# First expert layer on its 320 kept rows per expert, routed through DRAM by indirect DMAs, and a rearranged start of the attention

## The chip, the cores and the metric

The kernel runs on one NeuronCore of a Trainium2 chip, as one launch. The metric is the device time of the whole program in microseconds; a profile of one execution shows what each engine did and when. The engines are PE (TensorE, matmuls), DVE (VectorE), ACT (ScalarE), POOL (GpSimd) and SP (SyncE, which here only starts DMAs).

## The reference

Two layers, each a cross attention and a mixture of experts, each with a residual and a layernorm ahead of it, over 1024 tokens of width 128 and a context of 6404 rows. The change is in the first layer. Its attention is a plain softmax attention over the whole context. Its experts keep at most `cap` = 320 tokens each, in order of the token number:

```python
logits = x @ wr.T
vals, idx = jax.lax.top_k(logits, TOP_K)            # 2 of 8 experts
gating = jax.nn.softmax(sparse, axis=-1)
cap = max(8, int(max(1, T * TOP_K // E) * CAP_FACTOR))   # 320
pos = jnp.cumsum(mask.astype(jnp.int32), axis=0) - 1
keep = mask & (pos < cap)
...
xg = x_pad[dispatch]                                # (8, 320, 128)
h = _gelu(jnp.einsum('ecd,edf->ecf', xg, w1) + b1[:, None, :])
y = jnp.einsum('ecf,efd->ecd', h, w2) + b2[:, None, :]
wy = y * g[..., None]
out = jax.ops.segment_sum(wy.reshape(-1, D), dispatch.reshape(-1), num_segments=T + 1)[:T]
```

The second layer's attention samples the context near each query; its experts take every token, weighted by the gate.

## The kernel before, in words

The program is written by hand for each engine: five instruction streams (`block.sync`, `gpsimd`, `scalar`, `vector`, `tensor`) that wait on semaphores. Each engine runs its own stream strictly in the order written, so that order is the schedule.

Products that need more than one pass's precision are split in three: each operand is rounded to a high part (`...h`, type fp32r) and the remainder is kept as a low part (`...l`), and `three` (L1386 to L1388) issues high x low, low x high and high x high into the same PSUM bank.

The order in time:

- **Beginning of the attention.** The layernorm of x, its transpose by PE into `lnT`, the folded query matmul (L1383) and ACT's `qT` (L577); DVE rounds it to `qTh` (L856) and subtracts to `qTl` (L858). PE makes 1044 projected window keys (L1394, for the second layer's attention) and values (L1451), which ACT (L586, `keyT`) and DVE (L903, `vst`) take out of PSUM. For the first half of the queries PE makes the raw scores (L1416) tile by tile, 2048 context columns at a time and a last group of 260, and DVE reduces each to a maximum (L868). The maxima are turned to a row (L1423), ACT writes that row (`nmrow`, L603), and one matmul spreads it. POOL meanwhile subtracts the low parts of the context (L482 columns, L487 rows).
- **The attention loop**, 102 steps of 128 context rows by 512 queries: scores, the shift by the maximum, two exponentials on ACT (L635, L636), the low part on POOL (L504), sums on DVE, the value matmuls.
- **Routing.** Residual, layernorm, transposes (L1369), router logits (L1521); DVE finds the two largest and their softmax (L967 to L990), PE counts for each expert how many tokens came before (L1528, L1530), and the count masks the gate at 320 (L995).
- **The first expert layer.** `experts(0)` runs every expert over all 1024 tokens in two halves: 16 steps of 4 chunks of 128 hidden units. Each chunk is three matmuls up, a gelu on ACT (`hraw`, L693), the split into `hh` (DVE, L1050) and `hl` (DVE for chunks 0 and 2, L1053; POOL for 1 and 3, L466), and three matmuls down. The gate is spread over the partitions (L1564) and multiplies the result, which is summed in `accT` (L1014, L1023). ACT rounds each expert's weights as it goes (L648), POOL subtracts the low parts (L440). At the end `accT` is transposed back (L1633) and added to the residual `xres` (L1030).
- **The second attention**, from its own layernorm on, with positions computed on DVE, stored and read back by DMA, hats on POOL and ACT, and a dense loop over 16 batches; and **the second expert layer**, `experts(1)`, of the same build as the first, with two up matrices.

SP's stream holds all loads in one queue: context and first-layer weights first, the second layer's weights when the memory they share is free (L374 to L380).

## Time and profile before

| | us |
|---|---|
| Median of 3 runs | 701.3 (699.87 to 701.97) |
| The profiled execution, time | 701.95 |
| The profiled execution, span | 700.1 |
| PE busy | 605.3 (86%) |
| DVE busy | 575.9 (82%) |
| POOL busy | 434.9 (62%) |
| ACT busy | 369.4 (53%) |
| Mean granted clock of PE | 0.849 of full |
| Chain that ended last | PE 48%, DVE 27%, POOL 10%, issue 9% |

The span is the time from the first instruction to the last; the time of the execution holds a little more. Busy shares are averages over stages with different limits: the attention and the expert layers are bound by PE and DVE, the second attention runs with PE at half its clock. PE's two clock levels are 1.2 and 2.4 GHz; a granted clock of 0.5 is the lower.

### The profile page before, as it was taken

The page shows a single profiled execution, that of the slowest core. Times are in us where ns is not written, and L with a number is a line of the kernel's source. Part 1 is how long each engine was busy: PE and PEld are TensorE (multiplying, and loading weights), DVE is VectorE, ACT ScalarE, POOL GpSimd, SP SyncE. Part 2 cuts the span into 40 slices and gives each one's busy share as a digit, 9 for nine tenths or more (in the row PEclk, how much of TensorE's full clock was granted, in tenths as well). Part 3 has the DMA queues.
Part 4 walks back from the last instruction along what each step waited for, and adds up shares of the span by engine and source line. Part 5 has one row for each costly group of instructions (what it writes and reads, how often), then busy time and mean ns, then how long its engine had stood idle before and what let it go on. Part 6 is the DMA issues. An engine that isn't in the chain of part 4 may idle for free.

```text
span 700.1 us, 10318 instructions
## 1 busy us (share of the span) xinstructions
PE 605.3 (86%) x3478; PEld 471.0 (67%) x3478; DVE 575.9 (82%) x937; ACT 369.4 (53%) x678; POOL 434.9 (62%) x283
## 2 busy tenths in 40 slices
PE   5679999999998799999952659898777999999996
PEld 3447888767786667777632658787666677777774
DVE  5977999788997779999968699999538488787876
ACT  2605555665876465655536568784125344344431
POOL 0758777776997356677502299799505466676653
PEclk9959999999999599999965555555677899999999
DMA  8901000000003300000705100101000000000001
GB/s 329 298 1 32 1 1 0 1 1 0 1 0 112 129 1 1 0 1 0 241 0 37 37 14 26 37 28 40 27 3 1 1 0 1 1 1 1 0 0 31
DMA packets 35079, 25.21 MB, mean 36 GB/s; under 512 B 18653, under 2 KB 27530, under 8 KB 34638
## 3 DMA queue, kind: packets, MB, share of 16 engines
q1 hardware_dynamic: 34878, 23.77, 11.9%
q10 hardware_dynamic: 144, 0.72, 0.3%
q8 instruction: 30, 0.49, 0.3%
q14 instruction: 27, 0.22, 0.1%
HBM read 23.09 MB, written 1.40 MB: 35 GB/s over the span
## 4 chain that ended last, share of the span: by engine, by line
PE 48%; DVE 27%; POOL 10%; issue 9%; ACT 4%; DMA 1%; POOLq 0%; DVEq 0%; ACTq 0%
PE ps L1386 12%; PE ps L1388 11%; PE ps L1387 11%; DVE hh L1050 7%; POOL steps L534 6%; DVE mx L868 4%; PE ps L1673 2%; DVE gated L1014 2%; POOL hat L511 2%; DVE ps L1172 2%; PE ps L1416 2%; DVE att L1158 1%; DVE accT L1023 1%; PE ps L1369 1%; PE ps L1564 1%
## 5 line engine op out<-in xcount | busy, mean ns | idle before, releaser
L466 POOL TENSOR_TENSOR hl<-hraw,hh 128x512 fp32r<-128x512 f32 x80 | 116.1, 1452 | 105.1 <-DVE hh L1050 105.1
L504 POOL TENSOR_TENSOR pTl<-pT,pTh 128x512 fp32r<-128x512 f32 (+1 forms) x102 | 130.8, 1297 | 34.6 <-ACT pTh L636 17.2
L1050 DVE CAST hh<-hraw 128x512 fp32r<-128x512 f32 x128 | 91.5, 725 | 4.6 <-ACT hraw L693 4.5
L635 ACT ACTIVATE pT<-ps 128x512 f32<-128x512 f32 (+1 forms) x102 | 61.3, 601 | 58.7 <-DVE ps L917 56.4
L799 ACT ACTIVATE sg<-ps,late 128x512 f32<-128x512 f32 x64 | 43.9, 689 | 72.4 <-PE ps L1388 72.4
L1386 PE MATMUL ps<-lnTl,wh 128*128 128x512 f32 x192 | 78.2, 407 | 3.8 <-DVE hraw L1353 2.8
L440 POOL TENSOR_TENSOR wl<-w,wh 128x512 fp32r<-128x512 f32 x40 | 57.9, 1459 | 36.3 <-ACT wh L648 36.3
L1387 PE MATMUL ps<-lnTh,wl 128*128 128x512 f32 x192 | 77.0, 401 | 0.0
L1388 PE MATMUL ps<-lnTh,wh 128*128 128x512 f32 x192 | 76.9, 401 | 0.0
L534 POOL TENSOR_TENSOR steps<-hat,aseg 128x2080 f32<-128x2080 f32 x16 | 73.8, 4618 | 3.5 <-DVE att L1158 2.9
L1353 DVE SCALAR_TENSOR_TENSOR hraw<-ps,late,sg 128x512 f32<-128x512 f32 x64 | 47.6, 746 | 33.9 <-ACT sg L799 33.7
L1665 PE MATMUL ps<-keyT,qblk 128*128 128x49 f32 x256 | 56.5, 408 | 17.1 <-issue 7.4
L868 DVE TENSOR_REDUCE mx<-ps 128x1 f32<-128x512 f32 (+2 forms) x68 | 62.2, 939 | 9.7 <-PE ps L1416 9.6
L929 DVE TENSOR_TENSOR ps<-ps,pT 128x512 f32<-128x512 f32 x100 | 69.0, 690 | 0.5
L1665 PEld LDWEIGHTS ps<-keyT,qblk 128*128 128x128 f32 x256 | 56.3, 332 | 18.2 <-issue 12.9
L917 DVE TENSOR_TENSOR ps<-ps,nmB 128x512 f32<-128x512 f32 x76 | 52.8, 695 | 10.8 <-PE ps L1388 7.4
L693 ACT ACTIVATE hraw<-ps,late 128x512 f32<-128x512 f32 x64 | 43.7, 688 | 33.5 <-PE ps L1388 31.8
L636 ACT ACTIVATE pTh<-ps 128x512 fp32r<-128x512 f32 (+1 forms) x102 | 61.0, 598 | 0.0
L1386 PE MATMUL ps<-hl,wh 128*128 128x512 f32 x128 | 54.3, 424 | 2.1 <-POOL hl L466 2.1
L1053 DVE TENSOR_TENSOR hl<-hraw,hh 128x512 fp32r<-128x512 f32 x48 | 54.5, 1136 | 1.6
L1388 PE MATMUL ps<-hh,wh 128*128 128x512 f32 x128 | 50.5, 395 | 0.0
L1387 PE MATMUL ps<-hh,wl 128*128 128x512 f32 x128 | 50.5, 394 | 0.0
(208 smaller groups left out, 1334.7 us busy)
## 6 DMA issues: line engine op xcount, KB each, us to landing
w<-in_w SPq DMA_DIRECT2D x3, 2048.0 KB, 9.3
vwin<-window_values SPq DMA_DIRECT2D x64, 52.0 KB
ctxT<-in_ctxT SPq DMA_DIRECT2D x3, 1024.0 KB, 9.8
late<-in_late SPq DMA_DIRECT2D x1, 1019.0 KB, 12.7
early<-in_early ACTq DMA_DIRECT2D x1, 705.5 KB, 6.0
xres<-in_x SPq DMA_DIRECT2D x1, 512.0 KB, 5.5
window_values<-vst SPq DMA_DIRECT2D x1, 512.0 KB
out_x<-xres SPq DMA_DIRECT2D x2, 256.0 KB, 2.4
```

What stands on the lines that cost most here:

```text
L466: pool.tensor_tensor(hl[:, n % 2, c, :], hraw[:, c, :], hh[:, n % 2, c, :].bitcast(F32), ALU.subtract).then_inc(s_hlp, 1)
L504: pool.tensor_tensor(pTl[0:n, j % NPB, :], pT[0:n, j % NPB, :], pTh[0:n, j % NPB, :].bitcast(F32), ALU.subtract).then_inc(s_pl, 1)
L534: pool.tensor_tensor(hatw[:, g % 2, :].rearrange("p (s w j) -> p s w j", s=SEG, w=SW), hat[:, g % RING, :].rearrange("p (w j) -> p w j", w ...
L635: act.activation(pT[0:n, j % NPB, :], ps[0:n, j % 3, :], ACT.Exp).then_inc(s_p, 1)
L636: act.activation(pTh[0:n, j % NPB, :], ps[0:n, j % 3, :], ACT.Exp).then_inc(s_ph, 1)
L868: dve.tensor_reduce(mx[:, NTH * h + i, g:g + 1], src, mybir.AxisListType.XY if whole else X, ALU.max).then_inc(s_max, 1)
L929: dve.tensor_tensor(ps[0:n, 4 + h, :], ps[0:n, 4 + h, :], pT[0:n, j % NPB, :], ALU.add).then_inc(s_sum, 1)
L1050: dve.tensor_copy(hh[:, n % 2, c, :], hraw[:, c, :]).then_inc(s_hh, 1)
L1386: pe.matmul(dst, lhs_high, rhs_low, start=start, stop=False)
L1387: pe.matmul(dst, lhs_low, rhs_high, start=False, stop=False)
L1388: return pe.matmul(dst, lhs_high, rhs_high, start=False, stop=stop)
L1665: last = pe.matmul(ps[:, g % 2, b * WIN:(b + 1) * WIN], qblk[:, g // 2 % 2, at:at + QB, :].rearrange("p q h -> p (q h)"), keyT[:, n:n + WI ...
```

## The change

**The first expert layer** runs each expert on its own 320 rows. The layernorm writes its rows into `rows` (128 values, then eight gates, then eight return ranks, 576 B a row). `slots` turns the counts into two row numbers for each token; a token beyond 320 gets a number out of bounds, which the DMA drops. POOL sends every tile twice, by 16 indirect DMAs, into the DRAM table `chosen_rows` (`xtab`). SP reads an expert's 320 rows back in two DMAs (256 and 64 rows). PE transposes them, ACT and DVE split them, and each expert does 12 matmuls of 320 columns up and 12 down. The result is transposed back, scaled by its gate on DVE (`gated_rows`), and POOL scatters it by rank, three indirect DMAs an expert, into a second table `expert_rows` (`ytab`), where each token has two rows; SP reads them all at once, and DVE adds both to the residual. Both tables are filled with blanks ahead, by SP, during the attention. All weights of the layer are rounded by ACT and subtracted by DVE in one go, before the first expert; the low part takes the place of the weight.

**The beginning of the attention:** ACT writes `qTh` straight from PSUM; POOL subtracts `qTl` and adds the folded bias to the residual; the keys come behind the first raw scores, in other banks; the four last groups of 260 columns become one reduction; the turn of the maxima is one matmul of four rows, and DVE spreads them as a masked 4x512 tile.

The core of the diff:

```diff
+    SLOT_CHUNKS = [(a, min(P, CAP - a)) for a in range(0, CAP, P)]
...
         @block.sync
+            sp.wait_ge(s_blank, 1)
+            sp.dma_start(xtab.rearrange("(c p) w -> p c w", p=P), blank[:].unsqueeze(1).to_broadcast([P, E * CAP // P, ROW])
+                         ).then_inc(s_init, 16)
...
             sp.dma_start(w1_0[:], w1_0_in.rearrange("e d f -> d e f")).then_inc(in_w0[0], 16)
+            sp.wait_ge(s_sent, 16 * 2 * TT)
+            for e in range(E):
+                if e >= 2:
+                    sp.wait_ge(in_xg[e % 2], 32 * (e // 2))
+                last_at, last_n = SLOT_CHUNKS[-1]
+                sp.dma_start(xg[:, e, 0:NSC - 1, :], xtab[e * CAP:e * CAP + last_at, :].rearrange("(c p) w -> p c w", p=P)
+                             ).then_inc(in_xg[e % 2], 16)
+                sp.dma_start(xg[0:last_n, e, NSC - 1, :], xtab[e * CAP + last_at:(e + 1) * CAP, :]).then_inc(in_xg[e % 2], 16)
             sp.dma_start(w1_1[:], w1_1_in.rearrange("e d f -> d e f")).then_inc(in_w1[0], 16)
-            sp.wait_ge(s_wh, mats_done(0, E - 1))
-            sp.wait_ge(s_wl, mats_done(0, E - 1))
+            sp.wait_ge(s_ysent, 16 * E * NSC)
+            sp.dma_start(ypair[:].rearrange("p a i d -> p (a i) d"), ytab.rearrange("(c p) d -> p c d", p=P)).then_inc(in_y, 16)
+            sp.wait_ge(s_dn, E)
             sp.dma_start(w2_1[:], w2_1_in.rearrange("e d f -> d e f")).then_inc(in_w1[1], 16)
...
         @block.gpsimd
+                for i in range(TT):
+                    for r in range(2):
+                        pool.indirect_dma_start(out=xtab, out_offset=bass.IndirectOffsetOnAxis(slot[:, r, i:i + 1], 0),
+                                                in_=rows[:, i, :], in_offset=None, bounds_check=E * CAP - 1,
+                                                oob_is_err=False).then_inc(s_sent, 16)
...
+            pool.tensor_tensor(xres[:], xres[:], bias0[:].unsqueeze(1).to_broadcast([P, TT, D]), ALU.add).then_inc(s_bias0, 1)
+            for h in range(NH):
+                hs = slice(h * HALF, (h + 1) * HALF)
+                pool.wait_ge(s_qT, h + 1)
+                pool.tensor_tensor(qTl[:, hs], qT[:, hs], qTh[:, hs].bitcast(F32), ALU.subtract).then_inc(s_qTl, 1)
...
-            low_rows(1)
+            for k in range(1, 4):
+                low_rows(k)
             low_columns(3)
-            low_rows(2)
-            low_rows(3)
...
-            experts_lows(0)
+            send_rows()
+            for e in range(E):
+                send_results(e)
...
         @block.scalar
+                act.activation(qTh[:, hs], ps[:, 4 + h, :], ACT.Identity, bias=bqk[:], scale=qk_scale).then_inc(s_qTh, 1)
+                act.activation(qT[:, hs], ps[:, 4 + h, :], ACT.Identity, bias=bqk[:], scale=qk_scale).then_inc(s_qT, 1)
...
         @block.vector
+                cum = ps[:, 7, 0:TT * E].rearrange("p (i e) -> p i e", i=TT)
+                dve.tensor_tensor(cumx[:], cum, la("slot_base").unsqueeze(1).to_broadcast([P, TT, E]), ALU.add)
+                link(dve.tensor_scalar(lg[:], cum, CAP + 0.5, FAR, ALU.is_gt, ALU.mult))
...
+                dve.tensor_copy(slot[:], slotf[:]).then_inc(s_slot, 1)
...
+            for e in range(E):
+                for m, (w, high, low) in enumerate(SPARSE0):
+                    dve.wait_ge(s_wh, 2 * e + m + 1)
+                    dve.tensor_tensor(flat(low, e), flat(w, e), flat(high, e).bitcast(F32), ALU.subtract).then_inc(s_wl, 1)
...
+                    dve.tensor_copy(ah[:, e % 2, c, :], act0[:, c, :]).then_inc(s_hh, 1)
+                    dve.wait_ge(s_hh, k + 1)
+                    dve.tensor_tensor(al[:, e % 2, c, :], act0[:, c, :], ah[:, e % 2, c, :].bitcast(F32),
+                                      ALU.subtract).then_inc(s_hlv, 1)
...
+            dve.wait_ge(in_y, 16)
+            for h in range(NH):
+                ts = slice(NTH * h, NTH * (h + 1))
+                link(dve.tensor_tensor(xres[:, ts, :], xres[:, ts, :], ypair[:, 0, ts, :], ALU.add))
+                dve.tensor_tensor(xres[:, ts, :], xres[:, ts, :], ypair[:, 1, ts, :], ALU.add).then_inc(s_x, 1)
...
         @block.tensor
-            pe.wait_ge(in_cT[0], 16)
-            pe.wait_ge(s_bias0, 1)
-            for a, n, bank, at in KEY_CUT[:-1]:
...
-            pe.wait_ge(s_qTh, NH)
+            pe.wait_ge(s_qTh, 1)
             raw_scores(0, 0)
+            pe.wait_ge(in_cT[0], 16)
+            pe.wait_ge(s_b0, 1)
+            pe.wait_ge(s_qT, NH)
+            for a, n, bank, at in KEY_CUT[:-1]:
...
-            experts(0)
+            running_counts()
+            turn_rows(0)
+            for e in range(E + 1):
+                for c in range(FC):
+                    if e < E:
+                        up_chosen(e, c)
+                    if c == 0 and e + 1 < E:
+                        turn_rows(e + 1)
+                    if e >= 1:
+                        down_chosen(e - 1, c)
+                    if c == 1 and e >= 2:
+                        turn_results(e - 2)
+            turn_results(E - 1)
```

The instructions move as follows. First **POOL's stream** from the end of the attention loop (`pTl`) to the second attention (`hat`); before:

```order
L504 TENSOR_TENSOR pTl<-pT,pTh 4x512
L440 TENSOR_TENSOR wl<-w_0,wh 128x512 x3
L447 CAST b2h<-late 8x128
L449 TENSOR_TENSOR b2l<-late,b2h 8x128
L451 CAST expert_row<-early 8x1024
L466 TENSOR_TENSOR hl<-hraw,hh 128x512 x2
```

and with the change:

```order
L581 TENSOR_TENSOR pTl<-pT,pTh 128x512 x50
L581 TENSOR_TENSOR pTl<-pT,pTh 4x512
L525 DMA chosen_rows<-rows,slot 2560x144 x16
L533 DMA expert_rows<-yrow,xg 2048x128 x24
L589 TENSOR_TENSOR hat<-late,seg 128x520 x4
```

Before, two rows of `hl` and one of a weight's `wl` alternate to the end of the layer; with the change POOL has no tile of its own in this layer, and 40 DMAs.

Second, **PE's stream** at the beginning, from the transposes of the layernorm on (`mqk` is the folded query matrix, `early` holds the key and value matrices); before:

```order
L1369 MATMUL ps<-early,xn 128x128 x8
L1383 MATMUL ps<-lnT,mqk 128x512 x2
L1394 MATMUL ps<-ctxT,early 128x512 x2
L1394 MATMUL ps<-ctxT,early 128x20
L1416 MATMUL ps<-ctxTh,qTh 128x512 x4
L1451 MATMUL ps<-early,ctxT 128x128 x8
```

and with the change:

```order
L1497 MATMUL ps<-early,xn 128x128 x8
L1511 MATMUL ps<-lnT,mqk 128x512 x2
L1543 MATMUL ps<-ctxTh,qTh 128x512 x4
L1576 MATMUL ps<-ctxT,early 128x512 x2
L1576 MATMUL ps<-ctxT,early 128x20
L1582 MATMUL ps<-early,ctxT 128x128 x8
```

The first raw scores moved ahead of the keys; the values still follow the keys.

Third, **DVE's stream** in one step of the first expert layer (half the tokens of one expert) before:

```order
L1050 CAST hh<-hraw 128x512 x2
L1053 TENSOR_TENSOR hl<-hraw,hh 128x512
L1014 TENSOR_TENSOR gated<-ps,gB 128x512
L1050 CAST hh<-hraw 128x512
L1023 TENSOR_TENSOR accT<-accT,gated 128x512
L1050 CAST hh<-hraw 128x512
L1053 TENSOR_TENSOR hl<-hraw,hh 128x512
```

and for one of the four chunks of an expert, with what is done once for each expert, with the change (`ah`, `al` are the split hidden values, `xgl` the low part of the next expert's rows, `yrow` the gated results of the expert two back):

```order
L1162 TENSOR_TENSOR xgl<-ps,xgh 128x320
L1186 CAST ah<-act 128x320
L1188 TENSOR_TENSOR al<-act,ah 128x320
L1168 TENSOR_SCALAR yrow<-ps,xg 128x128 x2
L1168 TENSOR_SCALAR yrow<-ps,xg 64x128
```

All four low parts of the hidden values are DVE's now, on 320 columns and once per expert.

## Rows read from the trace of the kernel before

**Rows 1.** Windows by stage: us, busy (count) per engine, granted clock, DMA, GB/s.

```profile
54.20:226.60 172.40, 168.06 (x730) 131.95 (x729) 151.30 (x250) 111.87 (x210) 134.54 (x104) 0.99 0.04 13
...
235.80:355.60 119.80, 112.50 (x455) 81.77 (x455) 111.64 (x161) 65.29 (x100) 73.26 (x50) 0.96 0.12 36
```

**Rows 2.** Groups, 255 to 345 us: busy us, mean ns, then idle before.

```profile
L1050 DVE CAST hh<-hraw 128x512 fp32r<-128x512 f32 x53 | 41.5, 801 | 4.5 <-ACT hraw L693 4.5
...
L648 ACT CAST wh<-w 128x512 fp32r<-128x512 f32 x12 | 7.5, 624 | 1.8 <-PE ps L1388 1.8
```

**Rows 3.** Timeline of the beginning: start us, duration us, instruction.

```profile
15.02 2.01 PE L1394 MATMUL ps<-ctxT,early 128*128 128x512 f32 x6
...
15.22 0.69 ACT L577 ACTIVATE qT<-ps,bqk 128x512 f32<-128x512 f32 x1 [0.65 <-PE ps L1383]
...
20.97 1.49 DVE L903 TENSOR_TENSOR vst<-ps,early 128x512 f32<-128x512 f32 x3 [0.60 <-PE ps L1451]
...
22.38 24.71 DVE L868 TENSOR_REDUCE mx<-ps 128x1 f32<-128x2048 f32 x12
...
49.22 1.86 PE L1423 MATMUL ps<-early,nmx 128*1 128x128 f32 x8 [0.72 <-DVE nmx L874]
...
54.22 0.60 ACT L635 ACTIVATE pT<-ps 128x512 f32<-128x512 f32 x1 [0.97 <-PE ps L1480]
...
57.99 3.83 POOL L504 TENSOR_TENSOR pTl<-pT,pTh 128x512 fp32r<-128x512 f32 x3
```

**Rows 4.** Timeline of the routing on DVE and PE.

```profile
236.32 0.22 DVE L972 TENSOR_REDUCE m<-lg 128x8 f32<-128x64 f32 x1
...
239.04 0.95 DVE L979 SCALAR_TENSOR_TENSOR lg<-oh,lg 128x64 f32<-128x64 f32 x1
...
240.02 0.22 DVE L972 TENSOR_REDUCE m<-lg 128x8 f32<-128x64 f32 x1
...
241.30 0.17 DVE L981 TENSOR_TENSOR m<-m 128x8 f32<-128x8 f32 x1
...
241.93 1.71 PE L1530 MATMUL ps<-tmp,late 128*128 128x56 f32 x14
...
244.01 0.43 DVE L1050 CAST hh<-hraw 128x512 fp32r<-128x512 f32 x1
```

**Rows 5.** SP's timeline at 384 us, and DMA issues: count, KB each, us to landing.

```profile
384.17 6.43 SPq L399 DMA_DIRECT2D vwin<-window_values  x12
...
window_positions<-steps SPq DMA_DIRECT2D x2, 160.0 KB, 2.5
...
w<-in_w SPq DMA_DIRECT2D x2, 0.5 KB, 13.7
```

**Rows 6.** Groups of POOL over the whole span.

```profile
L504 POOL TENSOR_TENSOR pTl<-pT,pTh 128x512 fp32r<-128x512 f32 x100 | 128.2, 1297 | 34.5 <-ACT pTh L636 17.2 <-PE ps L1388 12.4 <-ACT pT L635 1.9
```

**Rows 7.** Timeline, DVE on smaller tiles.

```profile
229.99 2.14 DVE L839 TENSOR_SCALAR xn<-xres,mv,rstd 128x128 f32<-128x128 f32 x8
...
364.46 0.49 DVE L1106 TENSOR_TENSOR steps<-steps,late 128x320 f32<-128x320 f32 x1
```

**Rows 8.** Timeline of the end of the first expert layer on DVE.

```profile
352.48 0.68 DVE L1030 TENSOR_TENSOR xres<-xres,ps 128x512 f32<-128x512 f32 x1
...
355.59 0.64 DVE L833 BATCH_NORM_AGGREGATE mv<-stats 128x2 f32<-128x6 f32 x8
```

**Rows 9.** Timeline of PE, consecutive matmuls of 512 columns at both clock levels.

```profile
238.11 0.63 PE L1388 MATMUL ps<-lnTh,wh 128*128 128x512 f32 x1
...
238.54 0.63 PE L1386 MATMUL ps<-lnTl,wh 128*128 128x512 f32 x1
...
330.06 0.39 PE L1388 MATMUL ps<-hh,wh 128*128 128x512 f32 x1
330.29 0.39 PE L1386 MATMUL ps<-lnTl,wh 128*128 128x512 f32 x1
```

**Rows 10.** Windows, a stretch of the raw scores, columns as in rows 1.

```profile
31.00:42.00 11.00, 9.74 (x20) 5.47 (x20) 11.00 (x6) 0.00 (x0) 11.00 (x3) 0.54 0.32 118
```

More of the change, by code:

```diff
@@ L1069, in _ @@
+            layernorm(1, xres, NTH, rows)
             dve.wait_ge(s_vst, 64)
-            split_tokens(0)
             route(0)
-            for k in range(CHUNKS):
-                dve.wait_ge(s_act, k + 1)
-                split_hidden(0, *divmod(k, FC))
-            last_steps(0)
+            for e in range(E):
+                for m, (w, high, low) in enumerate(SPARSE0):
+                    dve.wait_ge(s_wh, 2 * e + m + 1)
+                    dve.tensor_tensor(flat(low, e), flat(w, e), flat(high, e).bitcast(F32), ALU.subtract).then_inc(s_wl, 1)
@@ L1412, in raw_scores @@
                     pe.wait_ge(s_cTh, g)
+                if h == 0 and g == len(RAW[0]) - 1:
+                    for t in range(NTH):
+                        last = pe.matmul(ps[:, bank + t, 0:b - a], qTh[:, t * P:(t + 1) * P], ctxTh[:, a:b], start=True, stop=True)
+                    last.then_inc(s_raw, 1)
+                    return
                 t = NTH * h + i
@@ L1420, in turn_maxima @@
                 pe.wait_ge(s_nmx, h + 1)
-                for i in range(NTH):
-                    t = NTH * h + i
-                    last = pe.matmul(ps[0:1, 5, i * P:(i + 1) * P], nmx[:, t:t + 1], ea("ident"), start=True, stop=True)
-                last.then_inc(s_nmT, 1)
+                pe.matmul(ps[0:NTH, 5, 0:P], nmx[:, NTH * h:NTH * (h + 1)], ea("ident"), start=True, stop=True).then_inc(s_nmT, 1)
             def spread_maxima(h):
@@ L1602, in up, with experts @@
                 last.then_inc(s_up, 1)
-            def experts(layer):
+            def experts():
                 for n in range(STEPS + 1):
```

546 lines of the change are left out of this document (326 added, 220 removed).

## The prediction

> **What bounds the kernel now.** I read the windows by stage first, then the groups of the first expert layer, then the timeline of the three places that the change rewrites, and last the DMA queues. The windows show two stretches that are long and full [rows 1]: the first attention (54.2 to 226.6 us, PE busy 168.06 of 172.40) and the first expert layer (235.8 to 355.6 us, PE 112.50 and DVE 111.64 of 119.80). Nothing can be hidden under either, so an expert layer that does less work gives its time back. In this layer every expert runs over all 1024 tokens. DVE's casts of the hidden values average 801 ns there [rows 2], against 0.43 us for the same instruction with GpSimd idle [rows 4]: GpSimd's own subtractions stretch them. A step (half the tokens, one expert) takes some 6.8 us: 108.5 us from the first cast at 244.01 [rows 4] to the residual at 352.48 [rows 8], for 16 of them.
>
> 0.3% of the time is 2.1 us; less than that no measurement of this kernel tells from no change.
>
> **Part 1, the beginning of the attention.** The chain there is: the first query rows, one raw score tile, its maximum, then the window values (`vst`), then twelve maxima of some 2.2 us each on DVE (12 in 24.71 us [rows 3]) and the turn of the maxima at 49.22, and the first exponential at 54.22. The change rounds the queries on ACT straight from PSUM and moves the residual and the low parts of the queries to GpSimd, which sat idle, so the first raw tile and its maximum come early. But the key matmuls, at 15.02 before, now stand behind the raw tile and behind all four query writes of ACT. The last write of ACT began at 15.22 and took 0.69 [rows 3]; a further one, overlapping it by some 0.2, puts the keys at about 16.4, so keys, values and the window values (three sums from 20.97 on, 1.49) come 1.4 us later, and the second maximum begins at 23.8 instead of 22.4. Eleven more end at 48.1. The last 260 columns are one reduction over four banks (about 1.1 us, by 2.2 us for 2048 elements) where four with waits stood; the turn is one matmul instead of four (1.86 us before); the row of maxima goes through DVE while PE already runs the first scores. I put the first exponential at 52.0, 2.2 us early. GpSimd began its first low part of the probabilities only at 57.99, because the last columns of the context kept its queue waiting behind the last value matmul; these columns now come last. That adds a little: I take **2.5 us** in all. Bounds: 0 (the keys' delay eats the rest) and 5 (the wait of GpSimd as well: the first tile and its rounded twin were out by some 55.3, 2.7 us before 57.99).
>
> **Part 2, the dispatch.** Removed: DVE's split of the tokens, GpSimd's low weights, and the eight gate transposes. GpSimd's subtractions were slowing the routing: DVE's first pass over the eight logits took from 236.32 to 239.04, 2.72 us, the same five instructions in the second pass 1.28 (240.02 to 241.30), and the mask between them 0.98 [rows 4]. Without them 2.1 us go. The counts (8 matmuls, to 243.64) then end at 241.7. Added: eight small DVE instructions for the slots and three for the gates, 0.256 us each by the second pass: the slots and gates stand at **244.5**, about when the old gates did.
>
> From there a chain begins that did not exist: 16 indirect DMAs on GpSimd's queue, of 128 rows of 576 B; their landing; SP's read of the first expert's rows; transposes, split, first matmul. No row of this trace shows a DMA issued by GpSimd, so its price p on that queue is bounded by its neighbours. Below, SP's window loads: 12 in 6.43 us, 0.54 us for 104 pieces of 512 B, with descriptors made by hardware [rows 5]. Above, two passes of GpSimd over a 128x512 tile, 1.3 us each [rows 6], once for the rows' list and once for the table's: 2.6. It is software on GpSimd that walks 128 rows, so I take one such pass, **p = 1.3**. 16p = 20.8, to 265.3. A landing is 2.5 us, as that of the window positions [rows 5]: 267.8. SP's two reads for expert 0 cost 0.5 of issue and 2.5 more: 270.8. Three transposes, ACT's rounding, and a DVE subtraction of 128x320 (0.49 [rows 7]) take 1.8: first expert matmul at 272.6, where it stood at 235.8 before. DVE's 16 weight subtractions (0.68 each, as the 128x512 sum in [rows 8]: 10.9 us, to 255.4) and ACT's 16 copies (0.624 each [rows 2], from about 239.8) lie inside this wait and cost nothing while p stays over 0.6.
>
> **Part 3, the experts.** 384 matmuls of 512 columns become 192 of 320. Consecutive matmuls of 512 columns start 0.23 us apart at the full clock and 0.43 at half [rows 9], so 320 columns are 0.142 or 0.267. For one expert PE has 24 of these and six transposes: 4.0 us at full clock, 7.6 at half. DVE has four casts (0.43 x 320/512 = 0.27), four subtractions (0.49), one more for the next expert's rows (0.49) and three scalings of 128 columns (0.27: eight in 2.14 [rows 7]), 4.34, with some 0.03 us between two (0.22 us long, 0.256 apart in [rows 4]): 4.7 us; its casts are no longer stretched, as GpSimd has no tiles to subtract. ACT stays under both. So DVE sets the pace at full clock and PE at half. I take 80% full clock: 5.3 us an expert, where two steps took 13.6. The first expert's 12 matmuls run at half clock (3.2 us, to 275.8); seven more: 312.9; the last expert's second half and its lag 2.5: 315.4.
>
> **Part 4, the way back.** Rounding, three transposes and three scalings: 1.9, to 317.3. The last three scatters 3.9 and landing 2.5: 323.7. GpSimd's 24 scatters cost 31.2 in all, from about 285 on (a result is scattered in the second expert after its own: 275.8 + 5.3 + 4), and keep up at this p (285 + 31.2 is before 321). SP's read of 1 MB in 512 B pieces: half of the 13.7 us that 2 MB in such pieces took [rows 5], 6.9, and 0.4 of issue: 331.0. The residual has one addition per half more than before: the old 3.1 us from the first addition to the aggregation (352.48 to 355.59 [rows 8]) plus 2 x 0.68: 335.5, against 355.6. **-20.1 us.** The loads of the last two weights now wait behind this read; at the pace of that queue they clear it some 20 us later, as the window positions are stored (13 us after the aggregation), so I cost them at nothing; if late, they would cost a few us there. SP's new waits hold back only weights of the second expert layer, GpSimd's only the hat distances, which start after the positions; the fill of both tables (2.5 MB) runs beside the first attention, on queues that are idle there. The second attention and second expert layer are unchanged.
>
> **Sum.** 20.1 + 2.5 = 22.6 off the profiled execution's 701.95 (its span is 700.1), which is 0.65 over the median 701.3: **679 us**. The gain is small against the 80 us of PE time removed (112.5 less 8 x 4.0), since the dispatch (244.5 to 270.8) and the return (317.3 to 331.0) put 40 us of DMA time on the path.
>
> **A rule against it.** The row first: DVE's casts stretch from 0.43 to a mean of 0.80 us beside GpSimd [rows 2, 4]. The Trainium skill (SBUF — State Buffer, section on its two separate sides) explains the trap that a DVE instruction on both shared ports keeps GpSimd from writing the descriptors of its DMAs. The rows agree on the shared resource; no row shows a GpSimd DMA beside DVE. By this rule the sum would be 690 instead of 679, as the second rival works out.
>
> **The rivals.**
> 1. *GpSimd's queue is the bound* (slower). At p over 1.65 the 24 scatters no longer keep up with the experts. For p = 1.3 + d the end moves by 16d and by the backlog, (285 + 24p) - 321: 40d - 4.8. The gain is gone at d = 0.69: from **p = 2.0** on it is slower, and at the upper bound 2.6 it gives 726. For it: software per row, 40 such DMAs, nothing else to hide behind. Against: 2.0 is more than a whole pass over 128x512.
> 2. *DVE and GpSimd hold each other up.* DVE runs its 16 subtractions back to back under the first 11 us of dispatch, and is some 90% busy in the experts. If each of about six scatters waits for one 0.68 us instruction: +4. If each result scatter waits for one subtraction of 0.49, 24 x 1.79 = 43 from 289 on: last scatter at 332 instead of 321. Together +11: 690.
> 3. *PE stays at half clock through the experts.* From 31 to 42 us, where PE worked in short bursts behind DVE, the clock was granted at 0.54 [rows 10]; here PE has 4.0 us of work in 4.7 and 512-column stages that are fuller hold 0.96 to 0.99 [rows 1]. At 7.6 an expert: +16 and +1.5 at the end: 697.
> 4. *The scatters are cheap*, p = 0.54 as on SP: 19 x 0.76 = 14.4 off: 665.
> 5. The change may not do in the beginning what it says: keys later, nothing won. That moves the sum by 2.5 only and lies in the range.
>
> **How the numbers follow.** Forecast 0.45; rival 1 0.12 (702 to 726 and more); rival 2 0.20; rival 3 0.10, half of it within or near the bound; rival 4 0.13. Faster by over 0.3%: 0.83; within: 0.04; slower: 0.13. The range takes in rivals 2, 3 and 4 with the bounds of part 1 (665 less 3) and the beginning of rival 1: 662 to 706.
>
> **What would show it.** In the changed profile: the first exponential near 52; the slots near 242 to 244.5 less the early gain; 16 GpSimd DMAs with starts 1.3 us apart; a first expert matmul 28 us after the gates; experts 5.3 us apart with DVE over 85% busy; the aggregation of the next layernorm 63 us after the first expert matmul. Scatters over 2 us apart, or PE at 0.5 through the experts, would prove the prediction wrong in its largest terms.

## The result, and the profile after

The changed kernel takes 680.93 us (median of 4 runs, 680.4 to 681.1) against 701.63 us for the kernel before (699.87 to 702.54): ratio 0.9707, 95% interval 0.9686 to 0.9727. It is faster by 20.7 us; the forecast was 679. Its profiled execution took 681.09 us, with a span of 679.2 us and a mean granted clock of 0.814.

Windows of the changed kernel over the two stretches of [rows 1], in the same columns (us, busy and count of PE, PE's weight loads, DVE, ACT, POOL, then PE's granted clock, DMA share, GB/s):

```profile
54.20:224.60 170.40, 167.03 (x720) 131.30 (x718) 151.54 (x250) 109.86 (x206) 129.88 (x102) 0.99 0.10 28
233.80:333.70 99.90, 42.39 (x258) 38.73 (x257) 54.25 (x154) 33.94 (x67) 42.58 (x40) 0.69 0.28 83
```

The attention is as full as it was. The expert layer is not: PE works 42 of 100 us, where it worked 112.50 of 119.80 [rows 1]. 70 us of matrix work are gone and 20 us of time; the difference is waiting.

Timeline of the changed kernel's beginning and routing (start, duration, instruction, idle before it):

```profile
23.91 24.26 DVE L940 TENSOR_REDUCE mx<-ps 128x1 f32<-128x2048 f32 x11
...
52.21 0.60 ACT L705 ACTIVATE pT<-ps 128x512 f32<-128x512 f32 x1 [1.69 <-PE ps L1612]
...
237.26 0.17 DVE L1066 TENSOR_TENSOR m<-m 128x8 f32<-128x8 f32 x1
...
238.10 3.10 PE L1662 MATMUL ps<-tmp,late 128*128 128x56 f32 x14
```

The first exponential moved from 54.22 [rows 3] to 52.21, the second expert maxima from 241.30 [rows 4] to 237.26: 4.0 us, half from the beginning and half from a routing without GpSimd's subtractions beside it. The counts then took 3.10 us where they took 1.71 [rows 4]: PE ran them at half clock now (granted 0.50 from 238 to 241.3; before, 0.93 from 240 to 244). The gates are written at 243.42.

GpSimd's queue (POOL) in the dispatch, three of its 16 sends:

```profile
244.47 1.32 POOL L525 DMA_INDIRECT chosen_rows<-rows,slot  x1 [24.10 <-issue]
...
249.51 1.51 POOL L525 DMA_INDIRECT chosen_rows<-rows,slot  x1 [0.30 <-issue]
...
253.13 0.97 POOL L525 DMA_INDIRECT chosen_rows<-rows,slot  x1 [0.30 <-issue]
```

The first five sends take 1.30 to 1.51 us each, the last eleven 0.97, with 0.30 between two. DVE's 16 weight subtractions end at 253.2, just where the price falls. The chain of waits goes on from the last send:

```profile
265.89 2.18 DMA chosen_rows<-rows,slot
268.09 0.36 SPq L418
268.49 2.27 DMA xg<-chosen_rows
270.80 1.00 PE ps L1771 x3
271.83 0.43 ACT xgh L750
272.26 0.62 issue
272.88 0.60 PE ps L1514
```

From 244.47 to 268.09 the path is GpSimd's issues and one landing, then a read of 2.7 us, and the first product of an expert at 272.88.

The way back: DVE's last three groups of result rows (experts 5, 6 and 7), then the first and the last of POOL's nine scatters for them, then the chain of waits:

```profile
308.72 0.85 DVE L1168 TENSOR_SCALAR yrow<-ps,xg 128x128 f32<-128x128 f32 x3
...
310.28 0.86 DVE L1168 TENSOR_SCALAR yrow<-ps,xg 128x128 f32<-128x128 f32 x3
312.36 0.86 DVE L1168 TENSOR_SCALAR yrow<-ps,xg 128x128 f32<-128x128 f32 x3 [1.22 <-PE ps L1780]
```

```profile
310.41 0.97 POOL L533 DMA_INDIRECT expert_rows<-yrow,xg  x1 [0.30 <-issue]
...
320.50 0.91 POOL L533 DMA_INDIRECT expert_rows<-yrow,xg  x1 [0.30 <-issue]
```

```profile
322.59 6.50 DMA ypair<-expert_rows
...
333.69 0.65 DVE mv L911 x8
```

The last results were ready at 313.22 (312.36 + 0.86), the last scatter had been issued at 321.41 (320.50 + 0.91). The reason is seen in DVE's rows: the results of the last three experts come within 3.65 us, at 309.57, 311.14 and 313.22, and nine scatters at 1.2 to 1.3 us make 11. DVE scales an expert's results two experts behind, so the last two groups follow each other without an expert's work between them. In the steady state an expert's three scatters took some 4.1 us with their pauses (1.11, 1.22 and 0.91 us), just inside its 4.4 to 4.5; the pile stands at the end. The aggregation of the next layernorm begins at 333.69 against 355.59 [rows 8]: 21.9 us gained there. 1.0 us of it is lost again by the end of the program (345.5 us from there to the end against 344.5).

### The profile page after: what moved, and what is told of

It is laid out like the page before. It is cut to its first block, busy times and chain, and to the rows that moved or that the text cites. A ratio compares the mean times of both kernels' runs of the same rounds, so it can differ in the third digit from the quotient of the medians.

```text
span 679.2 us, 9803 instructions
## 1 busy us (share of the span) xinstructions
PE 530.1 (78%) x3268; PEld 426.0 (63%) x3268; DVE 512.7 (75%) x919; ACT 336.8 (50%) x643; POOL 408.4 (60%) x278
## 3 DMA queue, kind: packets, MB, share of 16 engines
q0 software_dynamic: 1280, 1.83, 0.9%
## 4 chain that ended last, share of the span: by engine, by line
PE 50%; DVE 21%; POOL 12%; issue 9%; ACT 4%; DMA 3%; POOLq 0%; DVEq 0%; SPq 0%; ACTq 0%
PE ps L1514 13%; PE ps L1515 12%; PE ps L1516 12%; POOL steps L612 6%; DVE mx L940 4%; PE ps L1856 2%; POOL hat L589 2%; DVE ps L1300 2%; PE ps L1543 2%; POOL chosen_rows L525 2%; DVE att L1286 1%; PE ps L1497 1%; DVE hh L1139 1%; PE ps L1696 1%; PE ps L1653 1%
## 5 line engine op out<-in xcount | busy, mean ns | idle before, releaser
L512 POOL TENSOR_TENSOR hl<-hraw,hh 128x512 fp32r<-128x512 f32 x48 | 67.8, 1414 | 64.4 <-DVE hh L1139 64.4
L1514 PE MATMUL ps<-lnTl,wh 128*128 128x512 f32 x128 | 52.1, 407 | 3.3 <-DVE hraw L1481 2.2
L1515 PE MATMUL ps<-lnTh,wl 128*128 128x512 f32 x128 | 51.3, 401 | 0.0
L1516 PE MATMUL ps<-lnTh,wh 128*128 128x512 f32 x128 | 51.3, 401 | 0.0
L486 POOL TENSOR_TENSOR wl<-w,wh 128x512 fp32r<-128x512 f32 x24 | 32.1, 1356 | 26.2 <-ACT wh L718 26.2
L1139 DVE CAST hh<-hraw 128x512 fp32r<-128x512 f32 x64 | 44.0, 689 | 0.0
L1514 PE MATMUL ps<-pTl,ctxNh 128*128 128x512 f32 (+1 forms) x102 | 40.9, 401 | 2.6 <-POOL pTl L581 2.5
L1514 PE MATMUL ps<-qTl,ctxTh 128*128 128x512 f32 (+1 forms) x102 | 41.5, 407 | 0.7 <-ACT pTh L706 0.7
L1286 DVE TENSOR_REDUCE att<-steps 128x416 f32<-128x2080 f32 x16 | 37.0, 2311 | 5.9 <-POOL steps L612 5.7
L1543 PE MATMUL ps<-ctxTh,qTh 128*128 128x512 f32 (+1 forms) x100 | 34.8, 424 | 8.1 <-DVE mx L940 7.7
```

The lines of the kernel that those rows point to most:

```text
L512: pool.tensor_tensor(hl[:, n % 2, c, :], hraw[:, c, :], hh[:, n % 2, c, :].bitcast(F32), ALU.subtract).then_inc(s_hlp, 1)
L1514: pe.matmul(dst, lhs_high, rhs_low, start=start, stop=False)
L1515: pe.matmul(dst, lhs_low, rhs_high, start=False, stop=False)
L1516: return pe.matmul(dst, lhs_high, rhs_high, start=False, stop=stop)
```

## The experiments

Each experiment has a name, in brackets, by which the text refers to it. The ratios are to the kernel before, run on the same chip; the changed kernel itself was run again beside the last group.

**The beginning alone.** (`e_begin_only`) The kernel before, with the diff's parts for the beginning (bank of the queries, rounding on ACT, residual and low queries on POOL, one reduction and one turn of the maxima, order of the keys):

```diff
-                act.activation(qT[:, h * HALF:(h + 1) * HALF], ps[:, 2 + h, :], ACT.Identity, bias=bqk[:],
-                               scale=qk_scale).then_inc(s_qT, 1)
+                act.activation(qTh[:, hs], ps[:, 4 + h, :], ACT.Identity, bias=bqk[:], scale=qk_scale).then_inc(s_qTh, 1)
+                act.activation(qT[:, hs], ps[:, 4 + h, :], ACT.Identity, bias=bqk[:], scale=qk_scale).then_inc(s_qT, 1)
...
+            for h in range(NH):
+                hs = slice(h * HALF, (h + 1) * HALF)
+                pool.wait_ge(s_qT, h + 1)
+                pool.tensor_tensor(qTl[:, hs], qT[:, hs], qTh[:, hs].bitcast(F32), ALU.subtract).then_inc(s_qTl, 1)
```

> The kernel before with the new beginning of the attention and nothing else of the change (first expert layer dense, as before). If the beginning gains what the trace after showed at its end (first exponential 2.0 us earlier, aggregate of the second layernorm 1.9 us earlier), the whole run is 1.5 to 2.5 us faster than before: ratio 0.9965 to 0.9980. If the early gain is lost again in what follows (rival 5 of the prediction, the beginning gains nothing), the ratio is 1.000 within 0.0015.

Measured: 699.64 us, ratio 0.9959 (0.9940 to 0.9979). The beginning gains, some 2.9 us by the medians, a little over the range expected. The profiled execution (701.22 us) is one of the slowest of the twelve. In this one trace the first exponential is at 52.30 and the second layernorm's aggregation at 226.79, 1.84 earlier than before; but at the end of the expert layer only 0.33 us are left (355.26). Windows of this kernel, then of the kernel before, show where 1.5 us of it went:

```profile
240.00:244.00 4.00, 4.00 (x18) 3.90 (x19) 1.48 (x8) 3.02 (x4) 0.00 (x0) 0.50 0.00 0
244.00:248.00 4.00, 4.00 (x19) 2.75 (x18) 3.93 (x7) 2.24 (x4) 1.69 (x2) 0.74 0.00 0
```

```profile
240.00:244.00 4.00, 2.36 (x18) 2.31 (x18) 2.77 (x14) 2.47 (x4) 0.00 (x0) 0.93 0.00 0
244.00:248.00 4.00, 4.00 (x17) 2.76 (x16) 3.86 (x7) 2.69 (x5) 1.45 (x2) 0.64 0.00 0
```

The granted clock averaged 0.79 over these 8 us in the kernel before and 0.62 here, with full level only from some 246. The gain is 1.83 us at the second expert maxima (239.47 against 241.30) and 0.23 at the first cast of the experts (243.78 against 244.01). This is the first case of what other traces show again: a gain of one or two microseconds ahead of a stretch that starts at half clock is kept or lost with the moment at which the clock rises.

**Half of the sends.** (`e_half_sends`) Only the first choices are sent; the rows of the second choices are left out:

```diff
-                    for r in range(2):
+                    for r in range(1):
...
-            sp.wait_ge(s_sent, 16 * 2 * TT)
+            sp.wait_ge(s_sent, 16 * TT)
```

> The changed kernel sending each token to the expert of its first choice only: 8 indirect DMAs in the dispatch in place of 16; the second choices are left out. If the dispatch is one chain of DMA issues on POOL that nothing hides, at 1.275 us each alone, the first expert starts 10 us earlier (8 x 1.275 = 10.2) and the run is 9 to 11 us shorter than the changed kernel, about 671 us. If the dispatch were bounded by the landing of the rows or by VectorE's weight subtractions (they end at 253.2 us), the run is under 5 us shorter.

Measured: 671.17 us, ratio 0.9553 (0.9523 to 0.9584), 9.8 us under the changed kernel. The chain of waits:

```profile
256.02 2.16 DMA chosen_rows<-rows,slot
...
263.08 0.61 PE ps L1514
```

The last send starts at 256.02 instead of 265.89 and the first product comes 9.8 us earlier. The dispatch is a chain of issues that nothing hides.

**VectorE out of the dispatch.** (`e_tiny_subs`) Each subtraction becomes a copy of one column; the weights' low parts are left out of the products, whose matmuls stay as many:

```diff
-                    dve.tensor_tensor(flat(low, e), flat(w, e), flat(high, e).bitcast(F32), ALU.subtract).then_inc(s_wl, 1)
+                    dve.tensor_copy(cumx[:, e, m:m + 1], slotf[:, 0, e:e + 1]).then_inc(s_wl, 1)
```

> The changed kernel with the 16 subtractions that VectorE does on the first expert layer's weights during the dispatch replaced by copies of one column; the low parts of the weights are left out of the products (their matmuls take the high part with the low part of the tokens again, so TensorE does as much work). If VectorE and POOL hold each other up (rival 2), the first six sends come at 1.275 us in place of 1.6 to 1.8, the dispatch ends 2.2 to 2.6 us earlier and the run is about 2.3 us shorter, 678.6 us. If POOL's pace at the start has another cause (the first DMAs of a queue, the weights' load), nothing changes: within 0.7 us of the changed kernel.

Measured: 680.63 us, ratio 0.9671 (0.9639 to 0.9704): no gain that can be told from the changed kernel, whose interval overlaps. Its six runs go from 676.65 to 682.99 us, the profiled one took 681.80, so the total neither shows nor excludes the 2.3 us expected. But the dispatch did what contention predicts. POOL's last send:

```profile
263.78 0.97 POOL L525 DMA_INDIRECT chosen_rows<-rows,slot  x1 [0.30 <-issue]
```

Every send but the first costs 0.97, the last starts 2.1 us earlier and the first product comes at 270.72, 2.2 us earlier. Yet the last down product ends at 311.29, where the changed kernel's ended at 311.15. Windows of the experts' beginning, of the changed kernel first and of this one second:

```profile
270.00:274.00 4.00, 2.11 (x7) 1.58 (x8) 0.49 (x1) 1.71 (x2) 0.00 (x0) 0.50 0.58 144
274.00:278.00 4.00, 3.39 (x14) 2.71 (x13) 2.32 (x7) 2.38 (x5) 0.00 (x0) 0.66 0.52 139
278.00:282.00 4.00, 4.00 (x28) 3.76 (x27) 3.30 (x9) 2.13 (x5) 0.00 (x0) 1.00 0.71 164
```

```profile
274.00:278.00 4.00, 3.64 (x13) 2.79 (x13) 3.27 (x9) 2.10 (x5) 0.00 (x0) 0.50 0.48 114
278.00:282.00 4.00, 4.00 (x20) 4.00 (x19) 1.81 (x6) 1.46 (x4) 0.00 (x0) 0.64 0.83 268
```

The granted clock, the third figure from a row's end, came up at about 276.7 in the changed kernel and at 280.9 here, though PE began earlier. In this execution the gain of the dispatch was given back in the 4 us more at half clock.

**One scatter less for each expert.** (`e_two_returns`) The results of an expert's last 64 rows are left out:

```diff
-                for c, (a, n) in enumerate(SLOT_CHUNKS):
+                for c, (a, n) in list(enumerate(SLOT_CHUNKS))[:2]:
...
-            sp.wait_ge(s_ysent, 16 * E * NSC)
+            sp.wait_ge(s_ysent, 16 * E * 2)
```

> The changed kernel without the third scatter (64 rows) of each expert on the way back: 16 scatters in place of 24; the rows of slots 256 to 319 of each expert are left out of the sum. Theory A, the queue of POOL's scatters is behind at the end: 9 of them still stood to be issued when the results of the sixth expert were there, now 6, so the read of the pairs starts 3 x 1.275 = 3.8 us earlier (3 to 5 us), about 677 us against 681. Theory B, the scatters keep up with the experts and the last result sets the end: only the last one after the last result falls away, 1.3 us at most.

Measured: 677.82 us, ratio 0.9640 (0.9614 to 0.9667). The first of the last six scatters, and the last:

```profile
310.20 0.97 POOL L533 DMA_INDIRECT expert_rows<-yrow,xg  x1 [1.46 <-DVE yrow L1168]
...
316.58 0.97 POOL L533 DMA_INDIRECT expert_rows<-yrow,xg  x1 [0.30 <-issue]
```

The last scatter is issued at 317.55, 3.86 us earlier, with the experts as before (last results 313.08), and the aggregation comes 3.97 earlier. Theory A: POOL's queue sets the end of the layer.

**Result rows one chunk earlier.** (`e_early_rows`)

```diff
-                    if c == 2 and e >= 2:
+                    if c == 1 and e >= 2:
                         gated_rows(e - 2)
```

> The changed kernel with one line moved: VectorE weighs an expert's result rows after the second chunk of the step in place of the third, so that POOL's scatters of an expert can go out one chunk (1.1 us) earlier. Theory A, POOL's queue of returns sets the end (9 scatters behind the sixth expert's results): the last scatter ends 1.1 us earlier and the run is 0.8 to 1.2 us shorter. Theory B, the last expert's results set the end: no change, within 0.4 us.

Measured: 681.15 us, ratio 0.9694 (0.9672 to 0.9715): nothing gained. The pile is smaller: the last scatter ends 7.5 us behind the last results (322.44 against 314.94) where it was 8.2. But the last down product ended at 312.87, 1.7 us later than in the changed kernel, and again the clock stands behind it:

```profile
274.00:278.00 4.00, 3.65 (x14) 2.83 (x12) 2.17 (x6) 2.20 (x5) 0.00 (x0) 0.50 0.51 132
278.00:282.00 4.00, 4.00 (x15) 3.51 (x16) 2.15 (x6) 0.94 (x3) 0.00 (x0) 0.54 0.66 169
```

Up to 282 us this program issues the same instructions as the changed kernel (the moved line first counts in the third expert), and the first transposes start at 270.99 against 270.80. So the late rise is no effect of the moved line; that it differs from one execution to another is the reading that is left, but one profile of each program can't exclude another cause.

**TensorE kept busy in the dispatch.** (`e_warm`) ScalarE's idle copies release one extra matmul each, into a bank that nothing reads:

```diff
+            for k in range(40):
+                act.wait_ge(s_tick, k)
+                act.copy(act0[:, 0, :], early[:, 0:CAP]).then_inc(s_tick, 1)
             high_rows(0)
...
             running_counts()
+            for k in range(40):
+                pe.wait_ge(s_tick, k + 1)
+                pe.matmul(ps[:, 3, 0:192], ea("ident"), early[:, 0:192], start=True, stop=True)
             turn_rows(0)
```

> The changed kernel with idle TensorE kept busy during the dispatch: 40 matmuls into a bank that nothing reads, each released by one of 40 idle copies of ScalarE (about 21 us, from 246 to 267 us). It tests the clock as the place where the gain of the shorter dispatch went in e_tiny_subs (there the granted clock rose at about 281 us, in the changed kernel at about 276.6, and the last down product came at the same time in both). Theory clock: the granted clock is 1.0 when the experts begin, the first step takes 4.5 us as the later ones do, the last down product comes 1.5 to 2.5 us earlier than 311.15, the run is about 2 us shorter than the changed kernel. Theory VectorE: the steps are VectorE's, the clock at the beginning does not matter: the last down product within 0.5 us.

Measured: 681.43 us, ratio 0.9698 (0.9678 to 0.9718), the last down product at 312.22. Neither theory's time; the windows say why:

```profile
254.00:265.00 11.00, 11.00 (x46) 6.64 (x45) 0.00 (x0) 10.30 (x23) 8.56 (x9) 1.00 0.16 50
265.00:270.00 5.00, 0.68 (x4) 0.30 (x2) 0.00 (x0) 0.03 (x1) 1.15 (x2) 1.00 0.18 48
270.00:274.00 4.00, 2.49 (x9) 1.66 (x9) 0.49 (x1) 2.16 (x3) 0.00 (x0) 0.57 0.55 137
```

The extra work raised the clock to its full level, it ended before the rows had landed, and the clock fell back as the experts began. The next run, `e_bridge`, carries the extra work up to the landing:

```diff
-            for k in range(40):
+            for k in range(50):
```

> e_warm with 50 copies and matmuls in place of 40, so that TensorE's extra work reaches to the landing of the first expert's rows (about 270 us in place of 265; in e_warm the granted clock had risen to 1.0 at 250 us and had fallen to 0.5 again at about 270.7, after 4 us without work). Theory clock: the experts begin at 1.0, the first transposes take 0.45 us in place of 0.99, the last down product comes at 309 to 309.5 us in place of 311.15 to 312.9, the run is 679 us or less. If VectorE sets the steps whatever the clock: the last down product at 311 us.

Measured: 678.32 us, ratio 0.9659 (0.9629 to 0.9688), beside 681.50 of the changed kernel on that chip; the slowest of its six runs (679.69) is faster than the fastest of the six there (679.79).

```profile
265.00:270.00 5.00, 5.00 (x22) 3.07 (x22) 0.00 (x0) 4.68 (x11) 1.89 (x2) 1.00 0.16 44
270.00:274.00 4.00, 2.91 (x16) 1.79 (x15) 0.49 (x1) 2.66 (x5) 0.00 (x0) 1.00 0.57 140
274.00:278.00 4.00, 2.91 (x18) 2.44 (x18) 3.42 (x10) 2.42 (x6) 0.00 (x0) 1.00 0.55 137
```

Now the clock is full throughout, and from the first transposes (271.22) to the end of the last down product (310.05) it is 38.8 us. That stretch is 40.1 to 40.4 us where the clock came up some 6 us after the first transposes (the changed kernel, its second profile, e_two_returns and e_warm_subs) and 41.8 to 42.6 where it came up 10 to 12 us after them (e_early_rows, e_warm, e_tiny_subs, and e_warm_all below). So the first expert's clock is worth 1.3 us to 3.8 us. The expected 309 to 309.5 was missed by 0.6, as the dispatch itself was 0.4 later here.

**The late half of the subtractions moved behind the sends** (`e_warm_subs`), with e_warm's 40 matmuls:

```diff
+                if e == 4:
+                    dve.wait_ge(s_tick, 36)
```

> As e_warm, and the weight subtractions of the last four experts are moved behind most of the sends (released by ScalarE's 36th copy, at about 265 us), so that only 8 of the 16 run beside the dispatch. If both hold (contention of VectorE and POOL, and the clock), the sends end about 1 us earlier than in e_warm and, with the clock already up, the run is about 1 us shorter than e_warm, 678 us. If the clock still rises late, or the late subtractions hold up the first expert's low parts, no gain over e_warm or up to 1 us more.

Measured: 680.48 us, ratio 0.9685 (0.9663 to 0.9707). The 16 sends' starts lie 20.87 us apart (244.51 to 265.38) where they lay 21.42: half of the gain expected. The clock fell to 0.50 ahead of the experts here too, and the last down product came at 311.1. Inconclusive in the total.

**TensorE kept busy in all four waits** (`e_warm_all`: 7 matmuls ahead of the routing's transposes, 6 ahead of the counts, 40 in the dispatch, 40 in the way back); `warm` is the matmul of e_warm, its third number the first copy that releases it:

```diff
+            warm(2, 7)
             turn(1, rows)
             logits(0, la("wr0T"))
+            warm(2, 6)
             running_counts()
+            warm(3, 40, 0)
             turn_rows(0)
...
             turn_results(E - 1)
+            warm(3, 40, 40)
```

> As e_warm, and idle TensorE also busy ahead of the routing's transposes (7 matmuls), ahead of the running counts (6), and while the results come back (40, released by ScalarE's copies). In the changed kernel the granted clock is 0.5 in all of these stretches: logits 3.5 us, counts 3.1 us, and at the second attention's beginning transposes 2.27 and queries 3.64 us. Theory clock: the logits and counts save 1.5 us each, the second attention's beginning 2 to 3 us, with e_warm's 2 us some 7 us in all, about 674 us. If these stretches wait for other engines, or the extra matmuls do not raise the clock or are in the way: within 2 us of e_warm, or longer.

Measured: 680.23 us, ratio 0.9684 (0.9665 to 0.9702); the 674 expected were missed. The slots stand at 238.68, 4.0 us earlier than in the changed kernel. From the layernorm's aggregation to the slots it is 2.7 us less (13.3 against 16.0), close to the 3.0 expected of logits and counts; the other 1.35 us came ahead of the first extra matmul, 0.9 of it because the last value projections ran at full clock in this execution (1.14 us in place of 2.06). But the extra work of the dispatch ended 3.2 us ahead of the first transposes, the clock was at 0.50 from 270 to 278, and of 4.3 us at the first product 2.0 were left at the last.

**The changed kernel once more.** (`e_same`)

> The changed kernel itself, unaltered, on the same chip as the two beside it. Theory clock (the granted clock rises sooner or later after the first expert's products, by some 4 us, without any edit): in further profiles of the same program the rise may lie at 276 to 277 us as in the first, or at 280 to 282 us as in e_tiny_subs and e_early_rows, with the last down product 1.7 us later in the second case. Theory edit (the later rise came from those edits): the rise lies at 276 to 277 us and the last down product at 311.2 within 0.3 us again.

Measured: 681.50 us (679.79 to 682.24), ratio 0.9706 (0.9677 to 0.9735). In this second profile the clock came up at some 277.2, 6.0 us after the first transposes (5.9 in the first), and the last down product ended 40.3 us after them, as in the first. It doesn't decide between the theories: two rises of one program lie alike, and only e_early_rows speaks for a late one without an edit ahead of it.

**All together**, in two builds, `e_best` and `e_best2` (extra matmuls in all four waits, in the dispatch up to the landing, the late half of the subtractions behind the sends, result rows one chunk earlier), the second with the lines marked +:

```diff
-            for k in range(45):
+            for k in range(43):
                 act.wait_ge(s_tick, k)
-                act.copy(act0[:, 0, :], early[:, 0:CAP]).then_inc(s_tick, 1)
+                act.activation(act0[:, 0, :], early[:, 0:CAP], ACT.Gelu_apprx_tanh if k == 0 else ACT.Copy).then_inc(s_tick, 1)
...
             turn_rows(0)
+            warm(3, 5)
...
-            warm(3, 44, 45)
+            warm(3, 40, 43)
+            pe.wait_ge(s_x, NH)
+            warm(3, 10)
```

> All that paid in a trace, put together: extra matmuls ahead of the routing, ahead of the counts, through the dispatch up to the landing (45) and through the way back (44); the weight subtractions of the last four experts behind most of the sends; VectorE's result rows one chunk earlier. From e_warm_all's trace: slots 4.0 us earlier than in the changed kernel, so the first transposes at about 266 us; with the clock kept up the last down product at about 304.5 to 305.5; the second attention's beginning 2 us shorter. In all 7 to 9 us shorter than the changed kernel, 672 to 674 us, if the clock stays up over the gaps; if it falls again before the experts, 678 us.

Measured: 676.40 us, ratio 0.9641 (0.9605 to 0.9676). The clock fell at 270.8, 1.1 us into the first products, which had waited 1.09 us behind the transposes, and the layernorm's table was loaded on the path after the copies of the way back.

> e_best with its three leaks closed as its trace showed them: five matmuls between the first transposes and the first expert's products (there TensorE waited 1.09 us for ScalarE and the granted clock fell at 270.8), ScalarE's table for the gelu loaded by the first of its idle copies (1.28 us that stood between the first cast and the first gelu), and the copies of the way back ended early enough (40 in place of 44) that the table of the next layernorm is not loaded on the path (0.7 us there); TensorE is kept busy for the last part of that stretch by 10 matmuls behind VectorE's sums. Theory clock: the last down product 1.5 to 3 us earlier after the first transposes than in e_best (40.8 us there, 38 to 39 here), the run 673 to 674 us. If the clock falls all the same: 676 us, as e_best.

Measured: 676.44 us, ratio 0.9617 (0.9582 to 0.9652). Windows of its experts' beginning:

```profile
265.00:270.00 5.00, 5.00 (x24) 3.51 (x25) 2.71 (x5) 3.05 (x7) 0.00 (x0) 1.00 0.46 110
270.00:274.00 4.00, 3.05 (x20) 2.54 (x18) 2.00 (x6) 2.21 (x5) 0.00 (x0) 1.00 0.57 139
```

The clock stays up, the last down product comes 39.2 us after the first transposes, and the aggregation stands at 329.06, 4.6 us earlier than in the changed kernel. Its interval lies under that of the changed kernel (0.9686 to 0.9727): this version beats the kernel before and the changed one, the latter by 4.5 us between the medians (6.3 by the ratios; the two didn't run on one chip), and misses the 673 to 674 expected. The trace shows where: the extra matmuls ahead of the routing ran at half clock, 4.85 us, and were in the way. The transposes of the routing began 2.4 us after the first normalised rows, 0.5 in the changed kernel, so that the routing kept 0.7 of e_warm_all's 2.7 us and the first transposes of the experts came at 268.27 in place of 266. Behind the aggregation 0.4 us of the 2 expected are left at the end of the program (345.1 against 345.5).

## Why the prediction came out as it did, step by step

The total was met because misses of both signs cancelled; that is luck. Against the prediction's own times, less its early gain, the first product of the experts came 2.8 us late, the experts won 4.5, the way back lost 2.4 and the rest of the program 1.0. By the prediction's own steps:

- **Part 1** (2.5 us): the second maximum at 23.91 (23.8 forecast), the first exponential at 52.21 (52.0). 1.92 us were left at the second layernorm, as PE ran the last value projections at half clock in this execution (2.06 us in place of 1.14); e_begin_only has the part alone at 2.9 us by the medians.
- **Part 2, routing.** The 2.1 us without GpSimd's subtractions came. Forecast 242.0 for slots and gates with the early gain (244.5 less 2.5), measured 243.42: the counts cost 1.4 us more at half clock, a term left out, and the early gain was 0.6 smaller, while the small instructions behind the counts took 0.6 less than counted. From the gates to the first send 1.05 us passed (243.42 to 244.47), which the forecast put at nothing.
- **Part 2, p = 1.3.** The number was met, 1.275 between two starts alone, but by luck: it was taken as GpSimd's walk over 128 rows, and a scatter of 64 rows costs 0.91 us where 128 cost 0.97, so the price does not go by the rows. The bounds 0.54 and 2.6 both fall, and with them the rivals of cheap scatters and of a p over 2.0.
- **Part 2, cover.** The step "cost nothing while p stays over 0.6", of DVE's subtractions under the dispatch, failed: they stretch the sends, 2.1 us in all by e_tiny_subs. That is the second rival's mechanism at half its price for the dispatch.
- **Part 3** (5.3 us an expert): 4.44 measured, as PE was at full clock after the first expert (1.00 from 278 on) and not 80% of the time. From the first to the last product 38.3 us against 42.8. The mis-sized term is the share of full clock, 0.6 of the 0.9 us; the rest is DVE's pace, 4.7 in the forecast and 4.5 in the trace where DVE sets it.
- **Part 4, "keep up at this p".** This step failed. The forecast let 24 scatters run evenly from 285 on; three experts' results come at the end at once, and the queue ends 8.2 us after the last results, where 3.9 were forecast for three scatters. From the last down product to the aggregation it took 22.5 us against 20.1. This is the first rival's backlog without its condition p over 1.65 (by the prediction's own formula, 40d - 4.8, it would begin at p = 1.5); e_two_returns shows it.
- **Part 4, landing, read and sums.** 1.2, 6.5 and 4.6 us against 2.5, 7.3 and 4.5. The landing is counted here as the forecast did, from the end of the last issue (321.41 to 322.59); it was 1.2 in the dispatch too (266.86 to 268.09). So it was put 1.3 us too long in both places, which hid part of the misses beside it. The loads of the last weights cost nothing that can be seen: from the aggregation to PE's last output projection of the second attention it is 164.9 us against 164.3.
- **After that** nothing was forecast. 1.0 us is lost, in three parts: the 0.6 just named; 2.3 at DVE, below; and 1.8 won back in the second expert layer, whose first to last gate activation take 149.6 us against 151.4.

The Trainium skill (SBUF — State Buffer, section on its two separate sides) says that GpSimd can't write descriptors while DVE runs an instruction that holds both ports which the two share. By that, as the prediction applied it, the sum would have been 690. The trace agrees that there is a price, but a small one: a send grew from 0.97 to 1.30 to 1.51 us beside DVE's subtractions, and the scatters from 0.91 and 0.97 to at most 1.22 beside the experts' work, where the prediction had worked the rule out as a whole DVE instruction on about six sends (0.68) and on each scatter (0.49). That DVE's subtractions are the cause on the sends is shown by e_tiny_subs; that the shared ports are the way is not shown, as no run tells whether these subtractions hold both.

## What to carry to other kernels

Cutting the work of a stage moves its bound to what was hidden: here 40 indirect DMAs of 1.275 us on one queue, that lie on the path wherever results come at once; count the queue's pile at the last result, not its mean rate. A stage that follows 30 us of idle TensorE started at half clock here, so a gain ahead of it can be given back before the clock rises; read the granted clock of that stretch, window by window, before a theory is dropped because a total did not move. Weak edits should be judged by the stretch that they change and by runs of the total, as one profile can differ by 2 us there.

## What the runs showed of the hardware that was not expected

- An indirect DMA's price on GpSimd's queue hardly depends on its rows: with DVE idle, 0.97 us for 128 rows, 0.91 for 64, and 0.30 us to the next. Rows 64 to 128 are nearly free, the instruction is not.
- The moment of the clock's rise differs between executions with the same instructions up to it (276.7 in the changed kernel, some 281.7 in e_early_rows). The Trainium skill (TensorE: Matmul & The Clock Gate, Part 1) says that the number of matmuls which run before the rise varies from run to run of one kernel. The traces agree between these two programs; the two profiles of the changed kernel itself rose alike (5.9 and 6.0 us after the first transposes).
- DVE waits 2.4 to 2.7 us for nothing that the profile shows, ahead of the last residual of the second attention, in each of the twelve traces with the new dispatch, and 0.1 us behind PE in the two without it. The row of the changed kernel, then that of the kernel before:

```profile
500.94 0.29 DVE L1345 TENSOR_TENSOR xres<-xres,ps 128x128 f32<-128x128 f32 x1 [2.87 <-issue]
```

```profile
520.02 0.29 DVE L1217 TENSOR_TENSOR xres<-xres,ps 128x128 f32<-128x128 f32 x1 [0.61 <-PE ps L1673]
```

PE had ended at 498.55 in the first. In that gap, at 499, the DMA moved packets of the queues that the profile names instruction. The Trainium skill (Runtime: NRT & Kernel Launch, Instruction fetch mechanics) says that a taken branch outside of the loaded code waits for a fetch. Whether this is such a wait stays open: no run moved DVE's code alone.
